# Dense matmuls of a transformer layer given as two 64-column halves while attention runs

**Trace summary.** How to read it: one execution, slowest core, us unless ns; L and a number is a source line. 1 busy time by engine, 2 the same in 40 slices (tenths; PEclk the granted TensorE clock), 3 DMA queues, 4 the chain that set the end, 5 groups by cost and what they waited for, 6 DMA issues and landing times.

```text
span 607.5 us, 10571 instructions; the slowest of 8 cores (601.8 to 608.0 us)
## 1 busy us (share of the span) xinstructions
PE 550.4 (91%) x3553; PEld 220.8 (36%) x3553; DVE 264.3 (44%) x437; ACT 319.4 (53%) x449; POOL 178.0 (29%) x206
## 2 busy tenths in 40 slices
PE   1648999999999999999999999899999998997976
PEld 0324344433343333333333343333333333332433
DVE  4474344654554344332222253533434434343564
ACT  1010155776677576666576666666657656563000
POOL 5000144512222200111111132533443444434171
PEclk9988999999999999999999999999999999998889
DMA  7999400111110110300007180212111111111103
GB/s 187 197 208 207 46 2 1 35 36 36 36 36 2 36 36 1 105 1 1 1 2 109 30 124 17 70 70 71 71 69 70 71 66 41 71 70 69 71 0 138
DMA packets 18196, 38.12 MB, mean 63 GB/s; under 512 B 3401, under 2 KB 9569, under 8 KB 18145
## 3 DMA queue, kind: packets, MB, share of 16 engines
q1 hardware_dynamic: 7745, 26.84, 12.7%
q0 software_dynamic: 10400, 10.62, 12.4%
HBM read 39.68 MB, written 8.39 MB: 79 GB/s over the span
## 4 chain that ended last, share of the span: by engine, by line
PE 68%; ACT 9%; issue 8%; DVE 7%; DMA 6%; POOL 1%; ACTq 0%; DVEq 0%; SPq 0%; POOLq 0%
PE fb L523 34%; PE sc L598 10%; PE pv_o L616 10%; PE pv_d L620 7%; ACT p_sb L738 6%; PE sc L523 5%; DMA x_in<-x 4%; DMA wv<-wqkv 2%; DVE stats L645 2%; ACT r_sb L744 1%; DVE stats L646 1%; DVE wq L706 1%; DVE xn_b L662 1%; PE fb L569 1%; ACT ln_t L729 1%
## 5 line engine op out<-in xcount | busy, mean ns | idle before, releaser
L738 ACT ACTIVATE p_sb<-sc 128x1024 bf16<-128x1024 f32 (+1 forms) x320 | 267.8, 892 | 146.7 <-PE sc L598 146.3
L497 POOL TENSOR_TENSOR p_sb<-p_sb,tri_sb 128x256 bf16<-128x256 bf16 x128 | 88.2, 699 | 314.2 <-ACT p_sb L738 313.0
L616 PE MATMUL pv_o<-p_sb,v_sb 128*64 128x512 bf16 (+3 forms) x640 | 114.3, 359 | 3.4 <-POOL p_sb L497 1.8
L620 PE MATMUL pv_d<-p_sb,ones 128*64 128x512 bf16 (+3 forms) x640 | 108.8, 347 | 0.0
L598 PE MATMUL sc<-qa,k_fm 64*128 64x512 bf16 (+3 forms) x640 | 91.2, 349 | 13.0 <-ACT p_sb L738 11.3
L523 PE MATMUL fb<-wv,xnt 128*128 128x512 bf16 x352 | 87.8, 386 | 3.0 <-DVE xnt L683 2.5
L515 POOL TENSOR_TENSOR wq<-wq,bfn_bc 128x512 f32<-128x512 f32 x32 | 40.8, 1296 | 86.4 <-DVE xn_b L662 86.4
L616 PEld LDWEIGHTS pv_o<-p_sb,v_sb 128*64 128x64 bf16 x640 | 36.0, 108 | 78.1 <-issue 63.1
L523 PE MATMUL fb<-xnt,wk 128*128 128x512 bf16 x256 | 63.8, 380 | 0.0
L523 PE MATMUL fb<-xnt,wq 128*128 128x512 bf16 x256 | 63.0, 380 | 0.0
L729 ACT ACTIVATE ln_t<-mv,eps_t 128x1 f32<-128x1 f32 x32 | 9.4, 294 | 90.8 <-DVE mv L650 90.7
(11 more groups left out here) (64 smaller groups left out, 374.9 us busy)
## 6 DMA issues: line engine op xcount, KB each, us to landing
x_in<-x SPq DMA_DIRECT2D x31, 512.0 KB, 3.3
y<-wq SPq DMA_DIRECT2D x16, 512.0 KB, 2.7
wv<-wqkv POOLq DMA_DIRECT2D x2, 1024.0 KB, 18.4
wq<-wqkv POOLq DMA_DIRECT2D x2, 1024.0 KB, 40.3
wk<-wqkv POOLq DMA_DIRECT2D x2, 1024.0 KB, 47.0
wq<-wffn POOLq DMA_DIRECT2D x1, 2048.0 KB, 17.7
wk<-wproj POOLq DMA_DIRECT2D x1, 2048.0 KB, 16.8
k_fm<-x SPq DMA_DIRECT2D x1, 512.0 KB, 9.2
```

The source lines that it names most:

```text
L497: e.tensor_tensor(part, part, tri01[:].unsqueeze(1).broadcast_to((128, 2, 128)), ALU.mult).then_inc(s_mask, 1)
L616: e.matmul(pv_o[64 * hd:64 * hd + 64, off:512], v_sb[:, ki, (2 * p + hd) * 64:(2 * p + hd + 1) * 64], p_sb[:, n % P_BUFS, hd, off:512], st ...
L620: i = e.matmul(pv_d[64 * hd:64 * hd + 64, off:512], ones[:], p_sb[:, n % P_BUFS, hd, off:512], start=(ki == 0), stop=(ki == 4 * g + 3), ti ...
L738: e.activation(p_sb[:, n % P_BUFS, :, off:512], sc[:, n % 2, :, off:512], AF.Exp, bias=0.0, scale=0.125).then_inc(s_exp, 1)
```

**Timings so far.**

| | us |
|---|---|
| median of 3 runs | 609.63 (608.74 to 631.03) |
| the profiled execution | 610.1, span of its slowest core 608.0 |
| TensorE matmul busy, 81 to 550 us | 454.7 of 469 |
| share of the span: PE, ACT, DVE, POOL | 91%, 53%, 44%, 29% |
| share of the chain that ended last: PE, ACT, DVE, DMA | 68%, 9%, 7%, 6% |

**Reference program.**

```python
# x: (8, 2048, 1024) float32
x = x + attn(layernorm(x))      # qkv = x @ Wqkv + bqkv; 16 heads of 64, scale 1/8, causal softmax; @ Wproj + bproj
x = x + ffn(layernorm(x))       # x @ W.T + b + (x @ V_r) @ C.T
```

**Patch.** In `chain`, units of the attention stage give each matmul as two, one for weight columns 0 to 63 and one for 64 to 127, each into its half of the output's partitions, with the `tile_position` that the two heads of the sums have. The dense chains of the head and the tail, the transposes and the folded weights stay as they were.

```diff
             def chain(n, part, lhsT, rhs):
                 for kc in range(4 * part, 4 * part + 4):
-                    i = e.matmul(bank(n), lhsT(kc), rhs(kc), start=(kc == 0), stop=(kc == KC - 1))
+                    if n_head <= n < n_mid:
+                        for c in (0, 64):
+                            i = e.matmul(bank(n)[c:c + 64, :], lhsT(kc)[:, c:c + 64], rhs(kc), start=(kc == 0),
+                                         stop=(kc == KC - 1), tile_position=(0, c), skip_group_check=True)
+                    else:
+                        i = e.matmul(bank(n), lhsT(kc), rhs(kc), start=(kc == 0), stop=(kc == KC - 1))
                 if part == 1:
                     i.then_inc(s_u, 1)
```

**After the run.** The edit saved 1.4% of the run time.

The changed kernel took 600.0 us (median; 599.33 to 601.57) against 609.18 us before, in the same sitting: a ratio of 0.9857 with a 95% interval from 0.9842 to 0.9872. It is 1.4% faster, about 9 us. The ratio is taken from fast runs alone: one of the four runs before was a slow one (631.03 us), and the median of the other three is 608.74 us.

A forecast was written before the change was run, and what follows sets the result against it. TensorE, 97% busy at full clock, was taken as the limit between 81 and 550 us. Gain 13.5 less 2 for transposes, 2 for halves and 1 for waits is 8.5 us, hence 601 us, between 595 and 608.

The forecast's parts named there:

- The price of a change of mode: Attention stage, where full-array dense matmuls hand over to the sums' 128x64 mode: each switch costs about 0.1 us.
- The number of batches: Of 160 attention batches, an estimated 135 end their dense work in a chain before a sum: 135 x 0.1 = 13.5 us gained.
- That the halves run side by side: Dense matmuls in attention: two halves overlap, costing nearly nothing more; 0.002 us for each of 992 matmuls, 2 us.
- The transposes: Some 19 transposes inside the attention stay in full mode and need a switch of their own: about 2 us lost.
- Waits for ScalarE's exponentials: TensorE's idle time in the attention stage, 11.3 us before, was expected to grow by 1 us.
- The forecast's way to a slower kernel: Dense halves do not overlap: up to 0.22 us more per matmul, 820 us; a tenth showing, 630 us; slower had chance 0.09.

**Why the prediction was right.**

The forecast was 601 us, 8.5 us less than before, and the measured time was 600.0 us. The main cause of the gain is that dense parts and sums now have the same mode of the array, that is, the same division into tiles of 128 rows by 64 columns. One change of mode is gone in each of 139 batches, worth 0.1 us each, in a stage that TensorE bounds (busy 97% of the time before).

- **The price of a change of mode** was taken from the distances of starts in one batch as about 0.1 us. Over the whole stage, the excess of a dense part ahead of a sum over its columns' time fell by 0.09 us (median of 134), from 0.10 to 0.01, and the first pair of the sums lost 0.02 us. Putting 278 changes of mode back, by leaving a single matmul whole ahead of each sum, cost 0.106 us each and made the kernel 2.4% slower than it was before the change.
- **The number of batches** that end their dense work in such a part was estimated as 135 of 160; the trace has 139. Together these places gave back 14.5 us (0.104 each); the forecast had 13.5.
- **That the halves run side by side** held. Eight halves of 64 columns take 0.88 us, as four whole matmuls did. Where another dense part follows, the excess grew by 0.013 us per part, 1.2 us for 95 such parts. The forecast had 2.
- **The transposes** that stayed in whole mode were priced at 2 us. A dense part ahead of one now takes 0.99 us instead of 0.88, at 11 places, and a transpose ahead of a dense part pays 0.09 us more, at 9 places: together 2.0 us.
- **Waits for ScalarE's exponentials** grew by 1.5 us (11.3 to 12.8); the forecast had 1. The rest of TensorE's idle time in the stage grew by 0.9 us, and some 0.5 us went to other small steps; neither stood in the forecast.

The terms as measured give 14.5 - 1.2 - 2.0 - 1.5 - 0.9 - 0.5 = 8.4 us, and the attention stage became 8.3 us shorter. So the mechanism was right and each term about its size, but that the sum came out within 0.2 us is partly luck: the gain was 1.0 us larger than forecast and the halves 0.8 us cheaper, and the waits and small steps took 1.9 us of that back. The forecast's way to a slower kernel, that the halves do not overlap, is refuted by the same pace of 0.88 us. (Its two times, 820 us in full and 630 us for a tenth, have different bases: 218 us were added to 601 us, and 22 us to the 609 us of before.)

It is the equality of mode and not the halving that counts. With the dense matmuls in four quarters of 32 columns the kernel took 1.0041 times the time before: the dense pace was the same, and the step ahead of the sums was back at 0.96 us. With the dense matmuls whole and the sums also made whole (both heads summed with the first head's exponentials), it took 0.9809 times the time before, so the step can be removed from either side.

The Trainium skill has a rule that bears on this: its page "TensorEngine Tiling (Array Packing)", in Key Properties, says that changing the tiling mode, and not just the tile, drains the engine. The traces agree that a change of mode costs time and add the price, 0.1 us at full clock; that the cost is a drain, no run here shows. The same page lists, in Gotcha 2, that column tiling excludes the fast weight load. The trace is compatible with that, though no run tests it: a load of 64 columns took 109 ns in the changed kernel, one of 128 columns in whole mode 98 ns before. The longer loads cost no more than the 0.013 us per part above; the loads ran while matmuls did.

What stays open: whether the 0.1 us is a draining array or the first weight load of the new mode, which doesn't run ahead. Before the change the first load of the sums took 0.11 us and started no earlier than its matmul; after it, it started 0.22 us ahead. The two causes would look alike, and no run tells them apart.

**What to carry to other kernels.**

Where TensorE is the limit and its program goes back and forth between tile modes, count the places where the mode changes and multiply by the price of a change, 0.1 us here: an estimate of what an ordering, or a common mode, can give. A dense matmul given as two column halves side by side cost nearly the same as the whole one here, on 512 columns (0.013 us more for four matmuls; shorter ones were not tried), so it can take the mode of its neighbour; but what stays in the old mode between such matmuls now pays on the way in (0.11 us) and on the way out (0.09 us). Subtract what the next engine in line, here ScalarE with its two score buffers, takes back in waits: 1.5 us here.

**What the runs showed of the hardware.**

The steps between different modes cost alike, as the excess over the columns' time up to the next start (medians of a stage): 0.10 to 0.12 us from the whole array to two column tiles, 0.13 us back, 0.11 us from column tiles to row tiles and from row tiles to either of the others, and 0.12 us from four column tiles to two. From one dense part to the next of the same mode it was 0.02 us whole and 0.035 us in halves. That the mode is the cause was tested at the steps into the sums, where the excess went and came back with the difference of mode, and at the transposes, where a dense part's excess rose from 0.02 to 0.13 us when the change made the modes differ; the steps from and to the scores changed mode in every kernel, so there it is argued and not shown.

Four matmuls on tiles of 32 columns, each with its own weight load, kept the pace of one whole matmul on 512 columns, 0.22 us; TensorE took 32 instructions, loads included, in 0.88 us.
